# Eleven matmuls of a tile of zeros in TensorE's waits of the head, and two bf16 matmuls in each pair

## The chip, the core and the metric

The kernel runs on one core of one Trainium2 chip. The metric is the device time of one execution in microseconds, as a median over runs.

## What is computed

Input x has the shape (16, 64, 32, 32): 16 images of 64 channels. Two residual blocks follow each other, each behind a group norm of 32 groups of two channels:

```
x = x + dct2d(groupnorm(x))            # 32x32 DCT over both sides
x = x + mamba(groupnorm(x), weights)
```

The second block is a state-space layer over 1024 tokens with 4 heads of 16 and a state of 32:

```
zxbcdt = u @ in_proj_w.T               # z0, x0 (gated MLP), z, xBC, dt
dt = softplus(dt + dt_bias)
xs, B, C = split(silu(conv4(xBC) + conv_b))
h = h * exp(dt * A) + dt * x * B       # scan over 1024 tokens
y = C . h + D * x
y = rmsnorm(y * silu(z)) * norm_w
out = concat(silu(z0) * x0, y) @ out_proj_w.T
out = out * sigmoid(relu(mean(out) @ se_w1 + se_b1) @ se_w2 + se_b2)
```

## The kernel before

Two images make a pair (128 partitions = 2 x 64 channels), and there are eight pairs. Every engine has one program written out by hand; semaphores join them. Data are f32, so a product on TensorE runs as two loads and two matmuls in the trace; only the decay differences (`diff`, L1075) and `decay_to` (L1050) are bf16 products.

**Head.** For pair 0 alone: TensorE's first DCT (`dct1`, L926) waits for VectorE's transposed x and for the constants; the norm's group averages (`norm`, L913 and L914) wait for VectorE's statistics; the second DCT (`dct2`, L932) waits for VectorE's transpose `ht`; VectorE turns the result, adds the residual and takes statistics (L468, L445, L396, L399); `norm2` averages them; POOL raises to the power -0.5; ScalarE writes the normed u (L737). From u come `project_dt` (L940), `project_z0` (L950), `project_x0` (L955), `project_z` (L960) and `sums`. SP sends four shifted copies of u into uu (L258 to L261), which the convolution `project_xbc` reads (L970, L971). The copies go through the same queue as the constant rows `lrow` and `rrow`, issued before them.

**A pair.** `step(n)` does the scan of pair n and, between its parts, the norms, DCTs and projections of pair n+1. The 1024 tokens are 8 chunks of 128. `diff(n, v)` makes decay exponents in one of four PSUM banks, ScalarE takes exp (L802), VectorE or POOL multiplies by C.B (L590, L361), and `main` multiplies by x (`main_rows`, L1087, 8 products of 64x32 for half a chunk). `main(n, range(0, 2))` runs chunks 0 and 1, each with the diff of chunk v+4 ahead of it. `state_y(n, 1)` (L1037, 32x32 tiles) adds what enters a chunk from the state, into the bank `ba[:, 1]`; before that it waits for `o_ready`, ScalarE's sums over the pair before (L825), which read this bank. Behind it come `norm2(m)` for pair n+1, the gates of the pair before, chunks 2 and 3, `main_late`, chunks 4 and 5, and the projections of pair n+1.

The last pair runs a written-out order of its own, with `keep_busy` (L909), ten products of the identity, in its waits.

The order on all engines is that of the code. SP's queue is in order too.

Of the kernel before, what the change touches and what calls it, by code (L numbers as in the profile page):

```python
# [24 lines left out]
P = 2 * CH  # L25
# [40 lines left out]
def later(m, by=1):  # L66

    return m >= by
# [17 lines left out]
def build(nc, x, const, weight, lrows, rrows, hrows, out):  # L86
# [3 lines left out]
    with ExitStack() as ctx:  # L90
        def sb(name, shape, dt=F32):
            return ctx.enter_context(nc.sbuf_tensor(name, shape, dt))

        def ps(name, shape):
            return ctx.enter_context(nc.psum_tensor(name, shape, F32))
# [39 lines left out]
        lrow = sb("lrow", [DROWS, UNITS, CHUNK], BF16)  # L135
        head_rows = sb("head_rows", [DROWS, CH], BF16)
        rrow = sb("rrow", [DROWS, HEADS, UNITS, CHUNK], BF16)
# [5 lines left out]
        st_dec = sb("st_dec", [P, STATE, SUBS])  # L143
# [18 lines left out]
        ba = ps("ba", [P, 2, HALF])  # L162
# [26 lines left out]
        def by_head(t):  # L189
# [3 lines left out]
        const_loaded, weight_loaded, rows_loaded = sem("const_loaded"), sem("weight_loaded"), sem("rows_loaded")  # L193
# [29 lines left out]
        o_done, o_ready, mean_ready, se1_done, se1_ready, se2_done, se_exp, se_step, res_ready = (  # L223
            sem(n) for n in ("o_done", "o_ready", "mean_ready", "se1_done", "se1_ready", "se2_done", "se_exp",
                             "se_step", "res_ready"))
        res_free = [sem(f"res_free{i}") for i in range(2)]
# [93 lines left out]

        @block.gpsimd
        def _(pool):
            nc.gpsimd.memset(rms_eps[:, :], RMS_EPS)
            nc.gpsimd.memset(mhalf[:, :], -0.5).then_inc(res_free[0], 16)
            nc.gpsimd.memset(st_dec[:, :, :], 0.0).then_inc(res_free[1], 16)
            nc.gpsimd.memset(e_ch[:, 0:SUB], 0.0)
            nc.gpsimd.memset(uu[:, :, :], 0.0).then_inc(zeroed, 1)
            pool.wait_ge(zeroed, 1)

            def norm(m, g):  # L330

                pool.wait_ge(var_ready, 2 * m + g + 1)
                nc.gpsimd.tensor_tensor(gs[g][:, 2:3], gs[g][:, 1:2], mhalf[:, 0:1], ALU.pow).then_inc(rstd_ready, 1)  # L333

            def residual(m, p):
                pool.wait_ge(dct_ready, m + 1)
                x1_new = x1[m % 3]
                nc.gpsimd.tensor_tensor(x1_new[:, :], x_in[p][:, :], x1_new[:, :], ALU.add).then_inc(x1_ready, 1)  # L338

            def x_dt(n):  # L340

                pool.wait_ge(gate_ready, n + 1)
                for b in range(2):
                    pool.wait_ge(xd2_ready, 2 * n + b + 1)
                    for odd in range(2):
                        at = odd * (2 * HDIM + HDIM)
                        nc.gpsimd.tensor_tensor(xdt[:, b, :, :, at:at + HDIM], turned_x(b)[:, :, odd::2, :],  # L347
                                                per_head(g_dt[:, :], b)[:, :, odd::2, :], ALU.mult)\
                            .then_inc(xdt_ready, 1)

            def direct_add(n, s):

                cols = slice(s * HALF, (s + 1) * HALF)
                pool.wait_ge(xd_ready, 2 * n + 2)
                pool.wait_ge(t1_ready, 2 * n + s + 1)
                nc.gpsimd.tensor_tensor(td[:, cols], td[:, cols], e_ch[:, cols], ALU.add).then_inc(td_ready, 1)  # L356

            def main(n, v):

                pool.wait_ge(l_ready, CHUNKS * n + v + 1)  # L360
                nc.gpsimd.tensor_tensor(gmat[v][:, :, :, :], gmat[v][:, :, :, :],  # L361
                                        cbs[:, :, v, :].unsqueeze(2).to_broadcast([P, 2, HEADS, SUB]), ALU.mult)\
                    .then_inc(gp_ready, 1)

            def step(n, p):
                norm(n + 1, 0)
                x_dt(n)
                residual(n + 1, 1 - p)
                main(n, 3)
                norm(n + 1, 1)  # L370
                direct_add(n, 0)
                main(n, 7)
                direct_add(n, 1)

            norm(0, 0)
            for b in range(2):
                nc.gpsimd.memset(ct[b][:, :], 0.0)
            nc.gpsimd.memset(bt[:, :, :, :, :], 0.0)
            nc.gpsimd.memset(xdt[:, :, :, :, :], 0.0).then_inc(zeroed, 1)
            pool.wait_ge(zeroed, 2)  # L380
            norm(0, 1)
            step(0, 0)
            for n in range(1, PAIRS - 1):
                step(n, n % 2)
            x_dt(PAIRS - 1)
            main(PAIRS - 1, 3)
            direct_add(PAIRS - 1, 0)
            main(PAIRS - 1, 7)
            direct_add(PAIRS - 1, 1)
# [510 lines left out]

        @block.tensor
        def _(pe):
            pe.wait_ge(const_loaded, 16)
            mm = nc.tensor.matmul

            def keep_busy(times):

                for _ in range(times):
                    mm(bb[:, 0, 0:P], C["ident"], C["ident"], start=True, stop=True)  # L909

            def norm(m, g):
                pe.wait_ge(mv_ready, 2 * m + g + 1)
# [3 lines left out]
            def norm1(m):  # L916
                norm(m, 0)

            def norm2(m):
                norm(m, 1)  # L920

            def dct1(m):
                pe.wait_ge(wt_ready, m + 1)
                pe.wait_ge(bt1_ready, 2 * m)
                for s in range(2):
                    last = mm(fa[:, s, :], C["dct"], wt[:, s * HALF:(s + 1) * HALF], start=True, stop=True)  # L926
                last.then_inc(dct1_done, 1)

            def dct2(m):
                pe.wait_ge(ht_ready, m + 1)  # L930
                for s in range(2):
                    last = mm(fa[:, s, :], C["dct"], ht[:, s * HALF:(s + 1) * HALF], start=True, stop=True)  # L932
                last.then_inc(dct2_done, 1)
# [158 lines left out]
            def main(n, chunks):  # L1092

                for i in chunks:
                    if i + 4 < CHUNKS:
                        diff(n, i + 4)
                    if i == 0:
                        pe.wait_ge(zeroed, 1)
                        pe.wait_ge(xdt_ready, 4 * n + 4)
                    if i % (CHUNKS // 2) == 0:  # L1100
                        pe.wait_ge(t1_ready, 2 * n + 1 + i // (CHUNKS // 2))
                    if on_pool(i):
                        pe.wait_ge(gp_ready, products_pool(n, i))
                    else:
                        pe.wait_ge(g_ready, products(n, i))
                    last = main_rows(n, i, 0)
                if i % (CHUNKS // 2) == CHUNKS // 2 - 1:
                    last.then_inc(yp0_done, 1)
# [34 lines left out]
            def step(n, p):  # L1143
                m = n + 1
                project_xbc(n, 0)
                if later(n):
                    y_squares(n - 1, 0)
                norm1(m)
                project_xbc(n, 1)
                turn(n)  # L1150
                totals(n)
                if later(n):
                    y_squares(n - 1, 1)
                cb(n, 0)
                dct1(m)
                state(n)
                cb(n, 1)
                diff(n, 0)
                dct2(m)
                diff(n, 1)  # L1160
                decay_to(n, 0)
                if later(n):
                    out_product(n - 1, 1 - p, 0)
                decay_to(n, 1)
                diff(n, 2)
                state_y(n, 0)
                if later(n):
                    out_product(n - 1, 1 - p, 1)
                diff(n, 3)
                main(n, range(0, 2))  # L1170
                state_y(n, 1)
                norm2(m)
                if later(n):
                    out_gates1(n - 1)
                main(n, range(2, 4))
                if later(n):
                    out_gates2(n - 1)
                main_late(n, 0)
                main(n, range(4, 6))
                project_dt(m)  # L1180
                project_z0(m, 0)
                project_z0(m, 1)
                main(n, range(6, 8))
                project_x0(m, 1)
                project_x0(m, 0)
                main_late(n, 1)
                project_z(m)
                sums(m)

            dct1(0)  # L1190
            norm1(0)
            dct2(0)
            norm2(0)
            pe.wait_ge(weight_loaded, 16)
            pe.wait_ge(setup_done, 8)
            project_dt(0)
# [149 lines left out]
```

## Time and profile before

| | before |
|---|---|
| median of 3 runs | 356.68 us (356.56 to 360.81) |
| the profiled execution | 356.48 us |
| its span, first to last instruction | 354.7 us |
| mean granted clock of TensorE | 0.956 |
| TensorE busy | 317.8 us (90%), 4804 matmuls |
| VectorE busy | 260.8 us (74%) |
| ScalarE busy | 203.9 us (57%) |
| POOL busy | 94.7 us (27%) |

Matmuls overlap in the trace and their ends are modelled, so a busy TensorE is not one at its peak; from the start of one to the start of the next is the better measure. A granted clock of 1.00 is 2.4 GHz, 0.50 is 1.2 GHz. L12 is line 12 of the kernel. "Issue" is time in which an engine waited for nothing that the profile shows.

### The profile page before, as it was taken

The page shows a single profiled execution, that of the slowest core. Times are in us where ns is not written, and L with a number is a line of the kernel's source. Part 1 is how long each engine was busy: PE and PEld are TensorE (multiplying, and loading weights), DVE is VectorE, ACT ScalarE, POOL GpSimd, SP SyncE. Part 2 cuts the span into 40 slices and gives each one's busy share as a digit, 9 for nine tenths or more (in the row PEclk, how much of TensorE's full clock was granted, in tenths as well). Part 3 has the DMA queues.
Part 4 walks back from the last instruction along what each step waited for, and adds up shares of the span by engine and source line. Part 5 has one row for each costly group of instructions (what it writes and reads, how often), then busy time and mean ns, then how long its engine had stood idle before and what let it go on. Part 6 is the DMA issues. An engine that isn't in the chain of part 4 may idle for free.

```text
span 354.7 us, 11089 instructions
## 1 busy us (share of the span) xinstructions
PE 317.8 (90%) x4804; PEld 181.2 (51%) x4804; DVE 260.8 (74%) x522; ACT 203.9 (57%) x345; POOL 94.7 (27%) x100
## 2 busy tenths in 40 slices
PE   2539989999899999999999999999899999997982
PEld 1214646455555556546455556455555546554650
DVE  3545597959947698888978797869947698849644
ACT  1014755577544875568546865577553875568641
POOL 2500045203440035203440144103430035203500
PEclk9858999999969999999999999999969999999997
DMA  8855120601260112702251113502250112502112
GB/s 282 189 121 155 31 71 18 167 18 26 61 169 16 33 68 61 182 15 88 54 134 58 41 61 93 151 23 80 61 122 0 36 68 63 121 18 83 24 43 118
DMA packets 21264, 28.56 MB, mean 81 GB/s; under 512 B 15328, under 2 KB 15328, under 8 KB 21216
## 3 DMA queue, kind: packets, MB, share of 16 engines
q1 hardware_dynamic: 21216, 27.86, 29.8%
q8 instruction: 38, 0.62, 0.7%
q14 instruction: 10, 0.08, 0.1%
HBM read 8.19 MB, written 4.19 MB: 35 GB/s over the span
## 4 chain that ended last, share of the span: by engine, by line
PE 71%; DVE 14%; ACT 7%; issue 5%; DMA 1%; POOL 1%; POOLq 0%; DVEq 0%; ACTq 0%
PE fa L970 8%; PE ba L1087 8%; PE fa L971 8%; PE fa L926 5%; PE fa L960 4%; PE ba L1120 4%; PE ba L1037 4%; PE ba L1131 4%; DVE ystack L610 3%; PE fa L950 3%; PE bb L1007 2%; DVE ht L460 2%; DVE st L567 2%; PE bb L996 2%; PE fa L996 2%
## 5 line engine op out<-in xcount | busy, mean ns | idle before, releaser
L1087 PE MATMUL ba<-gmat,xdt 64*32 64x64 f32 x2048 | 42.1, 228 | 3.2 <-issue 2.6
L1087 PEld LDWEIGHTS ba<-gmat,xdt 64*32 64x32 f32 x2048 | 32.6, 112 | 23.4 <-issue 22.9
L347 POOL TENSOR_TENSOR xdt<-xbt,g_dt 128x256 f32<-128x256 f32 x32 | 22.2, 723 | 69.0 <-DVE xd L559 69.0
L333 POOL TENSOR_TENSOR gs<-gs,mhalf 128x1 f32<-128x1 f32 x16 | 8.8, 548 | 111.7 <-DVE gs L407 111.7
L970 PE MATMUL fa<-uu,conv_w 128*128 128x512 f32 x64 | 34.1, 614 | 0.0
L971 PE MATMUL fa<-uu,conv_w 128*128 128x512 f32 x64 | 32.6, 591 | 0.0
L772 ACT ACTIVATE xbc<-fa,wgt 128x512 f32<-128x512 f32 x32 | 21.8, 681 | 16.2 <-PE fa L971 16.2
L737 ACT ACTIVATE u<-x,gs 128x1024 f32<-128x1024 f32 x8 | 9.9, 1241 | 32.3 <-DVE gs L412 32.3
L361 POOL TENSOR_TENSOR gmat<-gmat,cbs 128x512 f32<-128x512 f32 x16 | 20.3, 1269 | 29.8 <-ACT gmat L802 29.8
L338 POOL TENSOR_TENSOR x<-x_in,x 128x1024 f32<-128x1024 f32 x7 | 16.5, 2356 | 31.1 <-DVE x L468 31.1
L802 ACT ACTIVATE bb<-bb 128x512 f32<-128x512 f32 x32 | 18.2, 585 | 10.7 <-PE bb L1075 10.5
L610 DVE TENSOR_TENSOR ystack<-yg,ba 64x512 f32<-64x512 f32 x32 | 21.6, 675 | 2.4 <-ACT ba L821 1.8
L926 PE MATMUL fa<-wt,cst 128*128 128x512 f32 x32 | 17.2, 665 | 6.4 <-DVE wt L438 6.3
L590 DVE TENSOR_TENSOR gmat<-bb,cbs 128x512 f32<-128x512 f32 x32 | 21.0, 680 | 0.2
L356 POOL TENSOR_TENSOR td<-td,e_ch 128x512 f32<-128x512 f32 x16 | 20.3, 1271 | 0.0
L971 PEld LDWEIGHTS fa<-uu,conv_w 128*128 128x128 f32 x64 | 12.1, 189 | 15.4 <-issue 15.4
L932 PE MATMUL fa<-ht,cst 128*128 128x512 f32 x32 | 17.6, 675 | 2.6 <-DVE ht L460 2.6
L1037 PE MATMUL ba<-ct,st_t 32*32 32x64 f32 x480 | 16.6, 215 | 2.8 <-ACT o L825 2.8
L590 DVE TENSOR_TENSOR gmat<-fa,cbs 128x512 f32<-128x512 f32 x16 | 10.7, 667 | 11.0 <-ACT fa L802 11.0
L1120 PE MATMUL ba<-ysq,cst 128*128 128x512 f32 x32 | 17.0, 618 | 1.9 <-ACT ysq L813 1.9
L1007 PEld LDWEIGHTS bb<-ct,xbc 128*64 128x64 f32 x512 | 16.2, 138 | 4.8 <-issue 4.8
L808 ACT ACTIVATE td<-xbc,wgt 64x1024 f32<-64x1024 f32 x16 | 18.3, 1147 | 0.5
(149 smaller groups left out, 714.2 us busy)
## 6 DMA issues: line engine op xcount, KB each, us to landing
uu<-u SPq DMA_DIRECT2D x32, 256.0 KB, 4.0
x_in<-in_x SPq DMA_DIRECT2D x8, 512.0 KB, 5.6
ystack<-mlp SPq DMA_DIRECT2D x16, 256.0 KB, 3.6
out<-res SPq DMA_DIRECT2D x8, 512.0 KB, 2.8
rrow<-in_rrows SPq DMA_DIRECT2D x4, 512.0 KB, 8.7
ct<-xbc SPq DMA_DIRECT2D x16, 128.0 KB, 2.3
wgt<-in_weight SPq DMA_DIRECT2D x1, 803.5 KB, 7.1
cst<-in_const SPq DMA_DIRECT2D x1, 520.0 KB, 4.4
```

The costliest lines, as they stand in the source:

```text
L347: nc.gpsimd.tensor_tensor(xdt[:, b, :, :, at:at + HDIM], turned_x(b)[:, :, odd::2, :], per_head(g_dt[:, :], b)[:, :, odd::2, :], ALU.mult)\
L356: nc.gpsimd.tensor_tensor(td[:, cols], td[:, cols], e_ch[:, cols], ALU.add).then_inc(td_ready, 1)
L590: nc.vector.tensor_tensor(gmat[v][:, :, :, :], diff_banks[v % 4].rearrange("p (b h i) -> p b h i", b=2, h=HEADS), cbs[:, :, v, :].unsqueez ...
L610: nc.vector.tensor_tensor(ystack[b][r, cols], yg[r, cols], ba[r, s, :], ALU.mult)\
L772: nc.scalar.activation(xbc[b][:, s * HALF:(s + 1) * HALF], fa[:, s, :], ACT.Silu, bias=W[f"convb{b}"]).then_inc(xbc_ready, 1)
L926: last = mm(fa[:, s, :], C["dct"], wt[:, s * HALF:(s + 1) * HALF], start=True, stop=True)
L970: mm(fa[:, s, :], conv_w[:, b, 0, :], uu[:, b, s * HALF + 2:s * HALF + 2 + HALF], start=True, stop=False)
L971: mm(fa[:, s, :], conv_w[:, b, 1, :], uu[:, b, s * HALF:s * HALF + HALF], start=False, stop=True)\
L1007: last = mm(bb[t * SUB:(t + 1) * SUB, b, k * SUB:(k + 1) * SUB], xbc[b][:, steps], ct[b][:, steps], start=True, stop=True)
L1037: last = mm(ba[y_at:y_at + STATE, s, j * SUB:(j + 1) * SUB], st_t[r, q - 1, :], (ct if at == BROW[b] else xbc)[b][r, q * SUB:(q + 1) * SUB ...
L1087: last = mm(ba[r:r + 2 * HDIM, s, j * SUB:(j + 1) * SUB], xdt[steps, b, i, pair, odd * 2 * HDIM:(odd + 1) * 2 * HDIM], gmat[i][steps, b, 2 ...
L1120: mm(ba[:, s, :], C["batch"], ysq[:, s * HALF:(s + 1) * HALF], start=True, stop=True).then_inc(yss_done, 1)
```

## The change

It has three parts. In POOL's program the fill of `st_dec` with zeros goes ahead of two small ones. In TensorE's program, `zeros(times)` multiplies that tile by itself (128x512, f32) into `ba[:, 0]`, three times before the first DCT, once ahead of the second, five times ahead of `norm2(0)` and twice ahead of `project_dt(0)`: eleven in all. For the first three TensorE waits for the tile and no longer for the constants, which it waits for behind them. In a pair, `fill(n)` multiplies the bf16 tiles `lrow` and `rrow` (512 columns) into `ba[:, 1]`, once behind chunk 0 and once behind chunk 1. Nobody reads these products; `state_y(n, 1)` overwrites the bank. The last pair gets no fill.

```diff
+            nc.gpsimd.memset(st_dec[:, :, :], 0.0).then_inc(res_free[1], 16)
             nc.gpsimd.memset(rms_eps[:, :], RMS_EPS)
             nc.gpsimd.memset(mhalf[:, :], -0.5).then_inc(res_free[0], 16)
-            nc.gpsimd.memset(st_dec[:, :, :], 0.0).then_inc(res_free[1], 16)
...
         def _(pe):
-            pe.wait_ge(const_loaded, 16)
             mm = nc.tensor.matmul
+
+            def zeros(times):
+
+                none = st_dec[:, :, :].rearrange("p a k -> p (a k)")
+                for _ in range(times):
+                    mm(ba[:, 0, :], none[:, 0:P], none, start=True, stop=True)
...
+            def fill(n):
+
+                if later(n):
+                    pe.wait_ge(o_ready, 2 * n)
+                mm(ba[:, 1, :], lrow[:, 0, :], rrow[:, 0, 0:4, :].rearrange("p k i -> p (k i)"), start=True, stop=True)
...
-                main(n, range(0, 2))
+                main(n, range(0, 1))
+                fill(n)
+                main(n, range(1, 2))
+                fill(n)
                 state_y(n, 1)
...
+            pe.wait_ge(res_free[1], 16)
+            zeros(3)
+            pe.wait_ge(const_loaded, 16)
             dct1(0)
             norm1(0)
+            zeros(1)
             dct2(0)
+            zeros(5)
             norm2(0)
+            zeros(2)
             pe.wait_ge(weight_loaded, 16)
```

TensorE's program at its start, before (st_dec is the tile of zeros, wt and ht the two DCTs' inputs, mv the statistics, u the normed input):

```order
L926 MATMUL fa<-wt,cst 128x512 x2
L913 MATMUL fsm<-mv,cst 128x2
L914 MATMUL fsm<-mv,cst 128x1
L932 MATMUL fa<-ht,cst 128x512 x2
L913 MATMUL fsm<-mv,cst 128x2
L914 MATMUL fsm<-mv,cst 128x1
L940 MATMUL fsm<-u,wgt 32x256 x4
```

The same place in the changed program, where all later lines are 11 higher:

```order
L909 MATMUL ba<-st_dec 128x512 x3
L937 MATMUL fa<-wt,cst 128x512 x2
L924 MATMUL fsm<-mv,cst 128x2
L925 MATMUL fsm<-mv,cst 128x1
L909 MATMUL ba<-st_dec 128x512
L943 MATMUL fa<-ht,cst 128x512 x2
L909 MATMUL ba<-st_dec 128x512 x5
L924 MATMUL fsm<-mv,cst 128x2
L925 MATMUL fsm<-mv,cst 128x1
L909 MATMUL ba<-st_dec 128x512 x2
L951 MATMUL fsm<-u,wgt 32x256 x4
```

The matmuls of zeros stand at the end of each of TensorE's waits for another engine; nothing else changes its place.

TensorE's program of pair 1 around chunks 0 and 1, before, with what each waits for (L1075 is a diff, L1087 a chunk of main, L1037 state_y):

```order
L1087 MATMUL ba<-gmat,xdt 32x64 [waits t1_ready,g_ready,xdt_ready,zeroed]
L1087 MATMUL ba<-gmat,xdt 32x64 x7
L1075 MATMUL bb<-rrow,lrow 64x256 [waits g_ready]
L1075 MATMUL bb<-rrow,lrow 64x256 x3
L1087 MATMUL ba<-gmat,xdt 32x64 [waits g_ready]
L1087 MATMUL ba<-gmat,xdt 32x64 x7
L1037 MATMUL ba<-ct,st_t 32x64 [waits o_ready]
```

The same place in the changed program:

```order
L1098 MATMUL ba<-gmat,xdt 32x64 [waits t1_ready,g_ready,xdt_ready,zeroed]
L1098 MATMUL ba<-gmat,xdt 32x64 x7
L920 MATMUL ba<-rrow,lrow 128x512 [waits o_ready]
L1086 MATMUL bb<-rrow,lrow 64x256 [waits g_ready]
L1086 MATMUL bb<-rrow,lrow 64x256 x3
L1098 MATMUL ba<-gmat,xdt 32x64 [waits g_ready]
L1098 MATMUL ba<-gmat,xdt 32x64 x7
L920 MATMUL ba<-rrow,lrow 128x512 [waits o_ready]
L1048 MATMUL ba<-ct,st_t 32x64 [waits o_ready]
```

Two products (L920) have come in, and the wait for o_ready now stands ahead of the diff of chunk 5 too.

## Rows read from the trace of the kernel before

**Rows 1.** The page's chain that ended last: shares of the span by engine

```profile
PE 71%; DVE 14%; ACT 7%; issue 5%; DMA 1%; POOL 1%; POOLq 0%; DVEq 0%; ACTq 0%
```

**Rows 2.** That chain in order of time: start us, us on it, what

```profile
34.81 0.86 PE fa L971 x2
...
66.85 1.98 PE fa L960 x4
...
109.54 1.91 PE fa L960 x4
...
148.15 1.94 PE fa L960 x4
...
226.38 1.91 PE fa L960 x4
...
269.07 1.91 PE fa L960 x4
```

**Rows 3.** Stretches: length, busy time by engine, PEclk, DMA share, GB/s

```profile
96.00:98.00 2.00, 1.12 (x19) 0.73 (x18) 1.97 (x7) 0.24 (x1) 1.01 (x2) 0.98 0.19 59
98.00:100.00 2.00, 1.99 (x28) 1.27 (x28) 0.33 (x1) 1.00 (x1) 0.78 (x1) 0.50 0.04 8
...
256.00:258.00 2.00, 1.09 (x32) 0.61 (x32) 1.66 (x6) 0.86 (x1) 1.64 (x2) 1.00 0.04 8
258.00:260.00 2.00, 2.00 (x72) 1.89 (x72) 0.43 (x1) 1.59 (x4) 0.15 (x1) 0.58 0.29 63
...
324.00:326.00 2.00, 0.30 (x10) 0.04 (x4) 1.94 (x3) 1.95 (x4) 0.89 (x2) 1.00 0.21 82
```

**Rows 4.** Timeline, TensorE: start us, us, line, tiles, shape, count [idle before]

```profile
98.01 0.43 PE L1087 MATMUL ba<-gmat,xdt 64*32 64x64 f32 x6 [0.89 <-issue]
...
257.65 0.30 PE L1075 MATMUL bsm<-rrow,lrow 128*64 128x256 bf16 x2 [0.91 <-issue]
```

**Rows 5.** The page's DMA queues: packets, MB, share of 16 engines

```profile
q8 instruction: 38, 0.62, 0.7%
```

**Rows 6.** Timeline of the head, all engines

```profile
0.80 0.52 POOL L325 MEMSET st_dec<- 128x512 f32 x1
...
6.30 3.37 PE L926 MATMUL fa<-wt,cst 128*128 128x512 f32 x4 [6.30 <-DVE wt L438]
...
9.51 0.28 PE L913 MATMUL fsm<-mv,cst 128*128 128x2 f32 x2
...
12.58 3.66 PE L932 MATMUL fa<-ht,cst 128*128 128x512 f32 x4 [2.56 <-DVE ht L460]
...
20.74 0.59 PE L913 MATMUL fsm<-mv,cst 128*128 128x2 f32 x2 [4.50 <-DVE mv L399]
...
24.52 1.08 PE L940 MATMUL fsm<-u,wgt 128*32 128x256 f32 x8 [2.77 <-ACT u L737]
...
28.79 0.60 ACT L761 ACTIVATE z0s<-fa 128x512 f32<-128x512 f32 x1
...
33.68 1.12 PE L970 MATMUL fa<-uu,conv_w 128*128 128x512 f32 x2
```

**Rows 7.** Timeline, TensorE, the same work behind the head

```profile
48.98 1.99 PE L932 MATMUL fa<-ht,cst 128*128 128x512 f32 x4
...
60.60 0.64 PE L940 MATMUL fsm<-u,wgt 128*32 128x256 f32 x8
...
69.29 1.12 PE L970 MATMUL fa<-uu,conv_w 128*128 128x512 f32 x2
```

**Rows 8.** The tile uu up to 50 us: its last DMA issue, and times to landing

```profile
L261 SPq DMA_DIRECT2D uu<-u x1: 1307/1307/1307, 26.4 to 26.4; - x1
...
DMA to landing us min/median/max: 3.0/4.2/5.0
```

**Rows 9.** Timeline, TensorE, in pair 0: bf16 products of 512 columns, and the next group

```profile
52.43 0.41 PE L1050 MATMUL bsm<-lrow,head_rows 128*64 128x512 bf16 x2 [0.94 <-ACT e_ch L795]
52.67 0.39 PE L1075 MATMUL fa<-rrow,lrow 128*64 128x256 bf16 x4
```

## The prediction

> **What bounds the kernel now.** I read the chain of waits first, by engine: TensorE holds 71% of the span, so what is added to it or taken from it counts almost in full [rows 1]. Then the pieces of that chain in order of time, for the places where a pair's z projection (L960) starts [rows 2]. From one to the next is the period of a pair: 42.69 us from 66.85 to 109.54, 38.61 from there to 148.15, two of 39.1 each from there to 226.38, and 42.69 again to 269.07. These pairs run the same program, so two periods are about 4 us too long.
>
> The busy time by stretch says why [rows 3]. From 98 on, inside the first long period, the granted clock is 0.50, 1.2 GHz instead of 2.4; in the second it falls between 258 and 260 (mean 0.58). In the 2 us ahead of each fall TensorE worked 1.12 and 1.09 us. Idle time alone is not the reason: from 324 to 326 it worked 0.30 us and the clock stayed at 1.00. What differs is what else ran: ahead of the two falls it was small tiles (L1037 and L1087, 32 or 64 rows of the array).
>
> The idle time itself is named in the timeline: 0.89 us before 98.01 and 0.91 before 257.65, both put down to "issue", in the middle of a group of equal matmuls [rows 4]. Nothing is waited for there. Counted in TensorE's program (an f32 product is two loads and two matmuls, a bf16 product or a transpose one of each), these places are instructions 1987 and 6851, 4864 or 19 x 256 apart. The queue that carries instructions moved 38 packets and 0.62 MB, 16 KB each [rows 5]. So I read these gaps as TensorE waiting for the next block of its program.
>
> The head suffers from the low clock too. The stretch view reads 1.00 there until the first recorded change, but durations show it: the four matmuls of the first DCT took 3.37 us, those of the second 3.66, those of project_dt 1.08 [rows 6]; the same work later takes 1.99 (second DCT, of the first's size) and 0.64 [rows 7].
>
> **The change in the head.** A zero product is half a DCT: 1.69 us at the low clock (3.37 / 2); at the high one 0.86, as a product of this size holds the chain (L971, two matmuls [rows 2]). POOL fills the tile first now, so TensorE can begin by 1.3 us (0.80 + 0.52 or a little earlier [rows 6]). Three at the low clock take 5.1 us and end at 6.4, where the DCT starts now, 6.30. That the clock is up by then I take from the norm at 9.51, 3.2 us behind the first matmul of all: its two matmuls took 0.28 us, against 0.59 at 20.74. The DCT alone had raised the clock.
>
> Term by term: first DCT 3.37 to 1.99, -1.38. One zero product (0.86) in the 2.56 us wait ahead of the second DCT costs nothing; it and the earlier DCT should keep the clock up. Second DCT 3.66 to 1.99, -1.67. Five zero products (4.3 us) in the 4.50 us wait ahead of norm2 and two (1.7 us) in the 2.77 us ahead of project_dt are covered by VectorE's residual and statistics and by ScalarE's u. project_dt 1.08 to 0.64, -0.44. From its end (25.60) to the first convolution matmul (33.68) it is now 8.08 us with TensorE at work throughout. At the high clock ScalarE is the bound there: its silu of z0 ends 28.79 + 0.60 - 25.60 = 3.79 us behind project_dt, and z with the sums takes 2.44 (66.85 to 69.29 [rows 2, 7]), together 6.2, so -1.9. Sum of the head: -5.4.
>
> What is late next are the four shifted copies of u. The last is issued at 26.4 and lands at most 5.0 us later, at 31.4 [rows 8]. u comes 3.05 us earlier by the two DCTs, so they land by 28.3, and TensorE wants them at 33.68 - 5.4 = 28.3: just in time. Queueing behind the constant rows that are still being loaded would be paid one to one, up to about 1 us. Bounds for the head: -4.4 (that full 1 us) to -5.9 (no queueing, and some tenths from norm2 at the high clock, which I leave out).
>
> **The change in a pair.** A fill is one bf16 matmul of 512 columns on the full array, behind chunk 0 and behind chunk 1 of main. The trace has none of this form. Nearest is L1050, two of 512 bf16 columns onto 64 rows each, 0.24 us from their start to the next group's (52.43 to 52.67 [rows 9]). The lower end is half of it, 0.12; the upper is that time twice, 0.48, with the weight load uncovered. I take 0.24, since the array streams the same columns: 14 x 0.24 = 3.4 us (1.7 to 6.7). The Trainium skill, TensorE: Matmul & The Clock Gate (Back-to-back issue gap), gives 216 ns for 512 bf16 columns at the high clock; an estimate by it is 14 x 0.216 = 3.0 us.
>
> It is on the path. Behind the second fill stand state_y, for which VectorE's e_ch product waits, and norm2, from which u of the next pair comes. The wait on o_ready is moved ahead of chunk 1 from state_y, two groups later; were ScalarE's sum late, chunk 1 and the diff in front of it would wait with the fill, and be as late as state_y would have been.
>
> What fills can give back is the clock. A fall costs the long period less the short one, 42.69 - 38.61 = 4.08 us, less the gap of 0.89 in it: 3.2. I take both falls as gone, since 0.4 us of full-array work come to stand among the small tiles: -6.4.
>
> The gaps I leave at their sum. Eleven zero products add 44 instructions and the fills 4 a pair, so the block ends move to work that lies 44 to 72 instructions earlier. By my count two pairs get one at the start of chunk 0, where a block is used up fastest, as two pairs have 0.9 us now. The Trainium skill, Runtime: NRT & Kernel Launch (Instruction fetch mechanics), says that program comes in blocks of 16 KiB, 256 instructions, and that the cost of crossing into the next is mostly hidden. The 256 agree with these gaps; the cost does not, 0.9 us show here. By its rule there is nothing to move, and the sum is the same.
>
> **Sum**, against the profiled execution (356.48 us, of it 354.7 span; the median of the runs, 356.68, is 0.2 above): 356.48 - 5.4 + 3.4 - 6.4 = 348.1.
>
> **Rivals.** *One fall stays*, where a gap of 0.9 us now lands: 348.1 + 3.2 = 351.3. For it: the gap at 257.65 stands in the diff ahead of chunk 3 (L1075 onto bsm), with state_y, norm2 and chunk 2 between the second fill and it, so the fills are far from what runs just ahead of the fall. And five periods keep the clock without any fill, so chance of place has a part. The Trainium skill, TensorE: Matmul & The Clock Gate (What's actually happening), says the gate's window is free-running and doesn't start with the kernel; by that, moving all work 5 us ahead can bring or take a fall.
>
> *Both stay*, the fills only cost: 354.5.
>
> *The fills cost nothing*, because TensorE would have stood idle: 344.7. Against it: few pairs have idle time there.
>
> *Slower*: a tile of zeros does not raise the clock. No row here has a matmul of zeros. Then five take 8.4 us in a wait of 4.50 and two 3.4 in one of 2.77, the head is 4.6 us longer instead of 5.4 shorter, and with the falls as now it is 356.48 + 4.6 + 3.4 = 364.5. It is decided by whether the five take more than 0.9 us each.
>
> **How the numbers follow.** Forecast, no fall: 0.45 (346 to 350 by the head's bounds and most of the fill's). One fall 0.30, two 0.15, free fills 0.06, zeros at the low clock 0.04. The range, 344.5 to 354.9, takes in all but the last, and leaves out the outer part of each: about 1 in 10. A measurement of this kernel can tell about 2%, 7.1 us, from no change. Under 349.5 lie most of the forecast (0.38), the free fills and a tail of the one fall, together 0.46; over 363.8 only the last, 0.04; between them 0.50.
>
> **What would show it.** In the head: the first DCT at about 2 us, starting at 6.3 or 6.4; norm2 starting when its statistics are there (17.7), not behind zeros; the first convolution matmul at 28.3, and what it waits for. In a pair: each L920 at 0.24 us to the next start; periods of 39.1 (38.6 and two fills) and no stretch at 0.50 behind the head. The forecast is wrong if a stretch at 0.50 is left in any pair, if zero products behind the third take 1.69 us, or if periods without a fall are over 40.

## The result, and the profile after

| | changed kernel |
|---|---|
| median | 354.81 us (350.52 to 360.49, 12 runs) |
| the kernel before in the same session | 356.44 us (355.58 to 360.81, 12 runs) |
| ratio to before | 0.9899, 95% interval 0.9864 to 0.9933 |
| the profiled execution | 354.85 us, span 353.1 us |
| mean granted clock of TensorE | 0.979 |
| TensorE busy | 326.2 us (92%), VectorE 265.7 us (75%) |

So by the ratio it is about 1% faster, clear of noise but under the 2% that counts as a change; by the medians of all twelve executions it is 1.6 us faster, or 0.5%, with ranges that overlap. The two differ because all ratios here leave out executions more than 1.5% above the fastest of the same kernel, of the changed kernel four of twelve (358.6 to 360.5 us), so medians and ranges, which leave out nothing, stand beside them.

What the medians don't show is the spread: the changed kernel's executions lie 10 us apart, and the fastest, 350.5, is 4.3 us under its median. It goes with the clock: the mean granted clock is 0.989 in the execution of 350.5 us and 0.959 in that of 360.5. The profiled execution shows where the clock goes. First the chain that ended last, by engine and in order of time (start us, us on it, what), where the z projections of pairs 1 to 7 start; it answers to [rows 1, 2], and L971 is now their line:

```profile
PE 69%; DVE 16%; ACT 9%; issue 5%; POOL 0%; DVEq 0%; POOLq 0%; ACTq 0%
```

```profile
63.72 1.91 PE fa L971 x4
...
102.93 1.99 PE fa L971 x4
...
144.60 1.91 PE fa L971 x4
...
183.81 1.98 PE fa L971 x4
...
223.18 1.98 PE fa L971 x4
...
262.55 1.98 PE fa L971 x4
...
302.65 1.91 PE fa L971 x4
```

The same chain of the kernel before has two more rows that the comparison needs:

```profile
187.26 1.91 PE fa L960 x4
...
307.64 1.98 PE fa L960 x4
```

From the first convolution matmul (33.68 before, 29.81 after) through these starts to the end of the span (354.7 and 353.1), piece by piece:

| piece | before, us | after, us | difference |
|---|---|---|---|
| head, to the first convolution matmul | 33.68 | 29.81 | -3.87 |
| from there to pair 1's z projection | 33.17 | 33.91 | +0.74 |
| period of pair 1 | 42.69 | 39.21 | -3.48 |
| pair 2 | 38.61 | 41.67 | +3.06 |
| pair 3 | 39.11 | 39.21 | +0.10 |
| pair 4 | 39.12 | 39.37 | +0.25 |
| pair 5 | 42.69 | 39.37 | -3.32 |
| pair 6 | 38.57 | 40.10 | +1.53 |
| last pair, to the end | 47.06 | 50.45 | +3.39 |

The sum is -1.60. Pairs 1 and 5, the long ones of before, are short now. Pair 2 and the last pair have become long. Pair 6 is set against a short period of before; it is 0.7 us longer than pairs 4 and 5, of which a gap named below is 0.35, and the rest is not traced. The stretch view says why (length, busy time of PE, PEld, DVE, ACT, POOL, then PEclk, DMA share, GB/s); it answers to [rows 3]:

```profile
94.00:96.00 2.00, 2.00 (x82) 1.53 (x82) 1.65 (x6) 0.88 (x1) 1.66 (x2) 1.00 0.03 8
96.00:98.00 2.00, 2.00 (x82) 1.26 (x71) 0.97 (x2) 1.51 (x4) 0.55 (x2) 1.00 0.26 55
98.00:100.00 2.00, 2.00 (x37) 0.91 (x35) 1.93 (x3) 0.00 (x0) 2.00 (x2) 1.00 1.00 203
...
134.00:136.00 2.00, 1.51 (x58) 1.21 (x62) 1.05 (x3) 1.51 (x3) 1.50 (x2) 1.00 0.04 8
136.00:138.00 2.00, 2.00 (x85) 1.12 (x74) 0.76 (x2) 0.88 (x2) 1.05 (x1) 0.75 0.57 119
...
334.00:336.00 2.00, 1.79 (x22) 0.81 (x26) 0.00 (x0) 0.56 (x2) 0.00 (x0) 0.74 0.20 64
336.00:338.00 2.00, 2.00 (x60) 1.82 (x50) 0.51 (x1) 0.84 (x2) 0.00 (x0) 0.50 0.04 8
```

In pair 1, where the clock fell before 31 us behind the z projection, it is now at 1.00 from 94 to 100, 30 to 36 us behind it. But it falls in pair 2: a mean of 0.75 over 136 to 138 is half of that stretch at 0.50, so the fall is at 137.0, 34 us behind that pair's z projection. And it falls in the last pair at 335.0, which the kernel before did not. The clock's falls have not gone; they stand elsewhere.

TensorE's timeline around the fall in pair 2 (start us, us, line, tiles, shape, count, idle time before), which answers to [rows 4, 9]:

```profile
131.06 0.39 PE L920 MATMUL ba<-rrow,lrow 128*128 128x512 bf16 x1
131.38 0.24 PE L1048 MATMUL ba<-ct,st_t 32*32 32x64 f32 x1
...
134.49 0.41 PE L1086 MATMUL bsm<-rrow,lrow 128*64 128x256 bf16 x4 [0.63 <-issue]
```

The second fill takes 0.32 us to the next start and ends over 5 us ahead of the fall. The idle time put down to "issue" is one of 0.63 here; those of 0.89 and 0.91 in pairs 1 and 5 are gone. The chain in order of time has two more that the kernel before did not have there, one in pair 6 ahead of the diff of chunk 3, one in the last pair in the middle of `state_y`:

```profile
293.48 0.35 issue
...
325.83 0.81 issue
```

So the last pair's +3.39 is two things. Its first sum of squares over ysq, just ahead of the fall, starts 31.56 us behind the z projection (334.21 - 302.65) instead of 30.56 (338.20 - 307.64), and that 1.0 us has the gap of 0.81 in it. The other 2.4 us come behind that point, with the fall. The two sums of squares in the timelines, of before and of the changed kernel, both behind a wait of 1.40 us:

```profile
338.20 1.12 PE L1120 MATMUL ba<-ysq,cst 128*128 128x512 f32 x2 [1.40 <-ACT ysq L813]
...
334.21 1.35 PE L1131 MATMUL ba<-ysq,cst 128*128 128x512 f32 x2 [1.40 <-ACT ysq L813]
```

The head, from the same view of all engines, answers to [rows 6]:

```profile
1.31 5.49 PE L909 MATMUL ba<-st_dec 128*128 128x512 f32 x6 [1.31 <-POOL st_dec L323]
...
6.59 2.27 PE L937 MATMUL fa<-wt,cst 128*128 128x512 f32 x4
...
11.77 1.98 PE L943 MATMUL fa<-ht,cst 128*128 128x512 f32 x4 [1.60 <-DVE ht L460]
...
12.09 0.95 POOL L378 MEMSET bt<- 128x1024 f32 x1
...
12.41 2.46 DVE L424 TENSOR_SCALAR out_w<-wgt 128x64 f32<-128x64 f32 x2
...
12.73 2.14 DVE L426 TENSOR_SCALAR neg_b<-wgt 128x1 f32<-128x1 f32 x1
...
12.98 1.80 POOL L379 MEMSET xdt<- 128x2048 f32 x1
13.59 4.45 PE L909 MATMUL ba<-st_dec 128*128 128x512 f32 x10
...
14.95 1.25 DVE L468 STREAM_TRANSPOSE x<-fa 128x1024 f32<-128x1024 f32 x1
...
19.34 0.38 PE L924 MATMUL fsm<-mv,cst 128*128 128x2 f32 x2 [1.30 <-DVE mv L399]
...
22.71 0.64 PE L951 MATMUL fsm<-u,wgt 128*32 128x256 f32 x8 [0.94 <-ACT u L737]
```

The zeros do raise the clock: six matmuls take 5.49 us at first (0.92 each), ten take 4.45 later (0.45 each), and the DCTs take 2.27 and 1.98 us. But VectorE's transpose of the second DCT's result (L468) starts at 14.95, over 1 us behind that DCT's end. VectorE was still in its `set_up`: a line of it that writes one column (L426) took 2.14 us, and ended when POOL's fill of xdt did.

### The profile page after: what moved, and what is told of

Read it like the earlier page. It is cut to its first block, busy times and chain, and to the rows that moved or that the text cites. A ratio compares the mean times of both kernels' runs of the same rounds, so it can differ in the third digit from the quotient of the medians.

```text
span 353.1 us, 11154 instructions
## 1 busy us (share of the span) xinstructions
PE 326.2 (92%) x4833; PEld 184.0 (52%) x4840; DVE 265.7 (75%) x522; ACT 204.2 (58%) x345; POOL 94.6 (27%) x100
## 4 chain that ended last, share of the span: by engine, by line
PE 69%; DVE 16%; ACT 9%; issue 5%; POOL 0%; DVEq 0%; POOLq 0%; ACTq 0%
PE fa L981 8%; PE fa L982 8%; PE ba L1098 7%; PE ba L1048 5%; PE ba L1131 5%; PE fa L971 4%; PE fa L937 4%; PE ba L1142 4%; DVE ystack L610 3%; PE bb L1018 2%; DVE ht L460 2%; DVE st L567 2%; PE bb L1007 2%; PE fa L1007 2%; ACT o L825 2%
## 5 line engine op out<-in xcount | busy, mean ns | idle before, releaser
L1098 PEld LDWEIGHTS ba<-gmat,xdt 64*32 64x32 f32 x2048 | 31.3, 108 | 21.4 <-issue 21.0
L1098 PE MATMUL ba<-gmat,xdt 64*32 64x64 f32 x2048 | 40.2, 222 | 1.7 <-issue 1.0
L1131 PE MATMUL ba<-ysq,cst 128*128 128x512 f32 x32 | 17.9, 648 | 1.4 <-ACT ysq L813 1.4
L1048 PEld LDWEIGHTS ba<-ct,st_t 32*32 32x32 f32 x480 | 14.3, 105 | 7.5 <-issue 7.5
L1018 PE MATMUL bb<-ct,xbc 128*64 128x64 f32 x512 | 17.9, 223 | 0.2 <-ACT bt L782 0.2
```

The lines of the kernel that those rows point to most:

```text
L1018: last = mm(bb[t * SUB:(t + 1) * SUB, b, k * SUB:(k + 1) * SUB], xbc[b][:, steps], ct[b][:, steps], start=True, stop=True)
L1048: last = mm(ba[y_at:y_at + STATE, s, j * SUB:(j + 1) * SUB], st_t[r, q - 1, :], (ct if at == BROW[b] else xbc)[b][r, q * SUB:(q + 1) * SUB ...
L1098: last = mm(ba[r:r + 2 * HDIM, s, j * SUB:(j + 1) * SUB], xdt[steps, b, i, pair, odd * 2 * HDIM:(odd + 1) * 2 * HDIM], gmat[i][steps, b, 2 ...
L1131: mm(ba[:, s, :], C["batch"], ysq[:, s * HALF:(s + 1) * HALF], start=True, stop=True).then_inc(yss_done, 1)
```

## The experiments

E2, E4 and E9 have twelve executions like the changed kernel, the others six. The table has the median, range and ratio with its interval, and, of the one profiled execution of each, where pair 0's z projection starts and in which pairs the clock falls after the head (7 is the last; a fall in the final 6 us, which every kernel has, is not counted).

| kernel | median, us | ratio to before | z of pair 0 | falls in pairs |
|---|---|---|---|---|
| changed kernel | 354.81 (350.52 to 360.49) | 0.9899 (0.9864 to 0.9933) | 27.2 | 2, 7 |
| E1 zeros only | 351.2 (347.86 to 355.57) | 0.9806 (0.9748 to 0.9864) | 27.2 | 2, 3, 5, 7 |
| E2 fills only | 359.7 (354.11 to 362.76) | 1.0003 (0.9947 to 1.0059) | 31.4 | 1, 4, 5, 7 |
| E3 POOL's fills early | 355.99 (350.84 to 359.71) | 0.9867 (0.9789 to 0.9944) | 26.0 | 3, 4, 7 |
| E4 thin | 359.68 (357.62 to 363.24) | 1.0074 (1.0033 to 1.0115) | 30.5 | 2, 6, 7 |
| E5 zeros, POOL early | 351.62 (348.68 to 353.96) | 0.9796 (0.9729 to 0.9863) | 27.1 | 2, 3, 7 |
| E6 E5 and 2 late products | 350.63 (349.21 to 358.42) | 0.9767 (0.9703 to 0.983) | 25.9 | 2, 4, 6, 7 |
| E7 E5 and 4 late products | 351.54 (350.27 to 354.85) | 0.9834 (0.9768 to 0.9901) | 25.5 | 7 |
| E8 E5 and a busy last pair | 349.16 (348.56 to 355.24) | 0.9742 (0.9686 to 0.9797) | 25.5 | 3 |
| E9 E3 with the fills doubled | 357.34 (352.84 to 361.37) | 0.9965 (0.9915 to 1.0016) | 25.6 | 5, 6 |
| E10 E6 and E8 | 351.32 (347.69 to 355.36) | 0.9829 (0.9759 to 0.9899) | 25.6 | 5 |
| E11 E7 and E8 | 351.2 (349.35 to 352.84) | 0.9834 (0.9771 to 0.9896) | 27.4 | none |

### E1: the zeros without the fills

```diff
-                main(n, range(0, 1))
-                fill(n)
-                main(n, range(1, 2))
-                fill(n)
+                main(n, range(0, 2))
```

> The change without the two fills in a pair; the eleven products of zeros in the head stay. Theory A (the fills' work on the full array keeps the clock up behind chunks 0 and 1): falls of the clock come back in at least two pairs, each at 3.2 us; against the changed kernel's 354.8 the time is 354.8 - 14 x 0.33 + 3.2 to 6.4, so 353.4 to 356.6, and its head is as long as the changed kernel's (z projection at 27.2). Theory B (falls lie where an idle gap and the clock's own time happen to meet; the fills only cost their 0.33 us each): the number of falls stays at none to two and the time is 354.8 - 4.6 = 350.2, with periods of about 38.6.

Measured: 351.2, 3.6 us under the changed kernel (by the ratios 0.0093 x 357 = 3.3). The chain in order of time gives the periods, here of pairs 1 and 4, in which the clock did not fall:

```profile
62.89 1.98 PE fa L971 x4
...
101.89 1.91 PE fa L971 x4
...
185.50 1.91 PE fa L971 x4
...
224.46 1.91 PE fa L971 x4
```

39.00 and 38.96 us, against 39.21 to 39.37 with fills: two fills cost 0.2 to 0.4 us a pair, 1.5 to 2.9 in seven pairs. The profiled execution has falls in pairs 2, 3 and 5 and in the last, two more than the changed kernel's, and is the slowest of its six runs; the other five are 347.9 to 352.1. Theory B holds for the time: without the fills the kernel gains at least what they cost (the 3.3 to 3.6 us have the falls of both kernels in them). Its none to two falls this execution does not have; on the falls one execution says little, and E2 and E9 say more.

### E2: the fills without the zeros

```diff
             pe.wait_ge(res_free[1], 16)
-            zeros(3)
             pe.wait_ge(const_loaded, 16)
...
-            zeros(1)
             dct2(0)
-            zeros(5)
             norm2(0)
-            zeros(2)
```

> The change without the products of zeros; the two fills in a pair stay. Theory A (fills keep the clock up): no fall in pairs 0 to 6, head as before (z projection at 31.1), periods of 39.2: before's 356.5 + 14 x 0.33 - 2 x 3.2 = 354.7. Theory B (fills only cost, falls go where chance puts them): one or two falls are left in pairs or in the last pair, 356.5 + 4.6 - 0 to 3.2 = 357.9 to 361.1.

Measured: 359.7 against 357.0 of before in that session by the medians, a ratio of 1.0003, and a head as long as before's. Three falls stand in pairs, each about 33 us behind a z projection, and one in the last pair, more than the one or two of theory B. The time is in B's range, and its reading holds: the fills do not hold the clock.

### E3: POOL's fills ahead of its wait

```diff
-            norm(0, 0)
             for b in range(2):
                 nc.gpsimd.memset(ct[b][:, :], 0.0)
             nc.gpsimd.memset(bt[:, :, :, :, :], 0.0)
             nc.gpsimd.memset(xdt[:, :, :, :, :], 0.0).then_inc(zeroed, 1)
+            norm(0, 0)
```

> The changed kernel with POOL's fills of ct, bt and xdt moved ahead of its wait for the first statistics, so that they no longer lie beside VectorE's set_up. Theory A (VectorE's set_up took longer in the changed head, 2.14 us instead of 0.40 for a line of it, because POOL filled xdt at that time): the lines of set_up return to under 0.8 us, dct_out starts right behind the second DCT, the z projection of pair 0 starts at 25.9 instead of 27.2, and the time is 354.8 - 1.25 = 353.5. Theory B (set_up is slow for another reason, for example it waits for its constants): set_up is as late as in the changed kernel and the time stays at 354.8.

The timeline of its head:

```profile
12.65 0.15 DVE L426 TENSOR_SCALAR neg_b<-wgt 128x1 f32<-128x1 f32 x1
...
13.79 1.25 DVE L468 STREAM_TRANSPOSE x<-fa 128x1024 f32<-128x1024 f32 x1 [0.89 <-PE fa L943]
...
18.17 0.38 PE L924 MATMUL fsm<-mv,cst 128*128 128x2 f32 x2 [0.21 <-DVE mv L399]
```

L426 takes 0.15 us instead of 2.14, VectorE's transpose waits for the DCT and no longer for itself, and norm2 starts 1.17 us earlier; the z projection of pair 0 is at 26.0 instead of 27.2. Theory A of the head is shown. The Trainium skill, SBUF — State Buffer (Who interferes with whom), says that VectorE and POOL share one pair of ports, that a `tensor_scalar` may take it, and that whichever comes second waits for the whole instruction of the other; an operation with two SBUF inputs is not held by a POOL instruction that only writes. These rows agree in the main: the `tensor_scalar` lines waited, and the products of two tiles just before them (L420) took 0.85 us for four in the changed kernel, with POOL's fills of ct and bt beside them, and 0.85 in E3 without. But the wait held for more than one instruction: the first of these lines (L424) starts at 12.41, during the fill of bt, and ends at 14.87, behind the fill of xdt.

The time did not show the 1.2 us: 355.99 by the median, with an interval that holds both answers. The profiled execution has one fall more than the changed kernel's, which is the likely reason, and the stretch view holds a surprise:

```profile
172.00:174.00 2.00, 2.00 (x57) 1.39 (x60) 1.96 (x7) 0.50 (x1) 1.28 (x2) 1.00 0.04 10
174.00:176.00 2.00, 2.00 (x100) 1.64 (x95) 0.66 (x2) 1.89 (x4) 0.56 (x2) 0.65 0.12 25
```

The clock falls in pair 3, at 174.6, although TensorE is busy for all of both stretches and no gap stands there. The same holds for its fall in pair 4.

### E4: zeros and fills of one column

```diff
-                    mm(ba[:, 0, :], none[:, 0:P], none, start=True, stop=True)
+                    mm(ba[:, 0, 0:1], none[:, 0:P], none[:, 0:1], start=True, stop=True)
...
-                mm(ba[:, 1, :], lrow[:, 0, :], rrow[:, 0, 0:4, :].rearrange("p k i -> p (k i)"), start=True, stop=True)
+                mm(ba[:, 1, 0:1], lrow[:, 0, :], rrow[:, 0, 0, 0:1], start=True, stop=True)
```

> The changed kernel with every product of zeros and every fill cut to one column: as many instructions in the same places, hardly any work of the array. Theory A (the work of the zeros and fills sets the clock): the first DCT takes 3.37 us again, the z projection of pair 0 starts at about 31, and at least two falls stand in pairs; time 356.5 + 14 x 0.15 = 358.6 with two falls. Theory B (what moved the falls from pairs 1 and 5 to pair 2 and the last is that the ends of the program's blocks lie 44 to 72 instructions earlier): the falls stand in pair 2 and the last pair as in the changed kernel, none in pairs 1 and 5.

The timeline of TensorE:

```profile
6.61 3.75 PE L937 MATMUL fa<-wt,cst 128*128 128x512 f32 x4 [3.86 <-DMA cst<-in_const]
...
136.96 0.41 PE L1086 MATMUL bsm<-rrow,lrow 128*64 128x256 bf16 x4 [1.05 <-issue]
...
296.32 0.41 PE L1086 MATMUL bsm<-rrow,lrow 128*64 128x256 bf16 x4 [0.66 <-issue]
```

In the head it is the work that counts: the first DCT takes 3.75 us, and the z projection of pair 0 starts at 30.5 instead of 27.2. In the pairs the instructions count: the gaps of before in pairs 1 and 5 are gone, and gaps stand in pairs 2 and 6, the first ahead of the very instruction that waited 0.63 us in the changed kernel. In E4 as in the kernel before the two gaps are 4800 loads and matmuls apart; the other 64 of the prediction's 4864 are waits in TensorE's program, which the trace doesn't list. And the gap of pair 2 has 3216 loads and matmuls ahead of it (within two) in the changed kernel and in E1, E3 to E8, E10 and E11, although E1 has no fills and so other instructions at that place. So the gap goes with the count of instructions, as the prediction read it. Both theories are part right: falls stand in pairs 2, 6 and 7, as B says for 2 and 7, and the time, 359.68, is near A's.

### E5 to E7: the same products, later

E5 is E1 and E3 together. E6 and E7 put one and two products of 512 columns ahead of the diffs of chunks 6 and 7, in the bank that the diff writes next; E7's edit against E5:

```diff
+                if v >= 6 and n + 1 < PAIRS:
+                    for _ in range(2):
+                        mm(diff_banks[v % 4], lrow[:, 0, :], rrow[:, 0, 0:4, :].rearrange("p k i -> p (k i)"), start=True, stop=True)
                 diff_v = diff_banks[v % 4].rearrange("p (b h i) -> p b h i", b=2, h=HEADS)
```

> The products of zeros in the head and POOL's early fills of ct, bt and xdt, without the fills in the pairs. Theory A (the parts add: zeros about -4, early fills -1.2, fills +3.5 to 4.6): the z projection of pair 0 starts at 26.0, periods without a fall are 38.9, and the time is 351.2 - 1.2 = 350.0. Theory B (a shorter head only moves the falls about): the median stays at 351 or above, though the head is 1.2 us shorter.

> The same as the kernel with zeros and early POOL fills, with one bf16 product of 512 columns ahead of the diffs of chunks 6 and 7 in each pair (into the bank that the diff then writes), in the stretch of small tiles, some 30 us behind a z projection, where every fall of a pair has been seen so far. Theory A (the clock falls there for lack of work on the full array, and the fills of the change stood 2 to 3 us too early): no fall in pairs 0 to 6, all periods within 0.3 of 39.5, time 350.0 + 4.6 less the falls that the kernel without them has (3 to 7), so 347 to 352, with a narrower spread. Theory B (two products a pair are too little, wherever they stand): falls stay, and the time is 350.0 + 4.6 = 354.6, about that of the kernel with fills behind chunks 0 and 1 and early POOL fills.

> The same with two products of 512 columns ahead of each of the two diffs, so twice the work. Theory A (work on the full array in that stretch holds the clock): no fall in pairs 0 to 6 and periods of 39.8; time 350.0 + 28 x 0.25 less 3 to 7, so 350 to 354. Theory B: falls stay, 350.0 + 7 = 357 or more.

E5 came to 351.62, so its early POOL fills added nothing to E1 that can be measured; in its profiled execution the clock also fell once in the head (z at 27.1). E6 had falls in the profiled execution, its second slowest; four of its six runs are 349.2 to 350.8, two are 355 and 358. E7 had no fall in pairs 0 to 6 of its profiled execution, its six runs lie between 350.3 and 354.9, and its mean clock is 0.983 or more in every one; two of the six, 354.1 and 354.9, are over 2 us above the rest, and no trace shows from what. In time E7 equals E5, so the products paid for themselves and no more. Pair 2 in E7, by stretches:

```profile
131.00:133.00 2.00, 1.37 (x22) 0.58 (x22) 1.91 (x7) 0.61 (x1) 1.39 (x2) 1.00 0.05 12
133.00:135.00 2.00, 2.00 (x49) 1.18 (x52) 0.00 (x0) 0.82 (x3) 0.40 (x1) 1.00 0.17 37
135.00:137.00 2.00, 1.89 (x96) 1.27 (x87) 0.69 (x1) 1.07 (x3) 0.86 (x1) 1.00 0.75 164
```

and its gap there in the timeline:

```profile
132.92 0.30 PE L1095 MATMUL ba<-gmat,xdt 64*32 64x64 f32 x4 [0.63 <-issue]
```

The gap is as long as the changed kernel's and the clock stays at 1.00. With E3 this parts the two: a fall needs no gap, and a gap makes no fall by itself.

### E8: the last pair's wait

```diff
             main(PAIRS - 1, range(4, 8))
+            keep_busy(5)
             y_squares(PAIRS - 1, 0)
```

> The kernel with zeros and early POOL fills and, in the last pair, five products of the identity in TensorE's 1.4 us wait ahead of the last pair's first sum of squares. Theory A (the fall in the last pair, seen at 335 to 343 in the profile of every kernel with fills or zeros so far, comes from this wait): no fall in the last pair, a tail of about 47 behind its z projection instead of 50.3, time 350.0 - 3.3 = 346.7. Theory B (it comes from the small tiles ahead of the wait): the fall stays and the time is 350.0 to 350.5.

The timeline shows the five products in the place of the 1.40 us wait for ysq, and the wait gone:

```profile
329.48 1.38 PE L914 MATMUL bb<-cst 128*128 128x128 f32 x10
330.88 1.12 PE L1131 MATMUL ba<-ysq,cst 128*128 128x512 f32 x2
```

In the last pair the clock does not fall until 343.1, near the end, and from the last z projection to the end the kernel takes 48.0 us against 50.1 in E5. The time is 349.16, the lowest median of all. It is the only kernel whose whole interval lies more than 2% under before, and that interval lies under the changed kernel's; against E1, E5 to E7, E10 and E11 it overlaps and is not told apart. No kernel with these products (E8, E10, E11) has a fall in the middle of the last pair. Of the ten profiles without, all but those of the kernel before and E9 have one.

### E9: the fills doubled in the change's own places

```diff
-                mm(ba[:, 1, :], lrow[:, 0, :], rrow[:, 0, 0:4, :].rearrange("p k i -> p (k i)"), start=True, stop=True)
+                for _ in range(2):
+                    mm(ba[:, 1, :], lrow[:, 0, :], rrow[:, 0, 0:4, :].rearrange("p k i -> p (k i)"), start=True, stop=True)
```

> The changed kernel with POOL's fills early and each fill behind chunk 0 and chunk 1 done twice: four products of 512 columns a pair, as many as in the run with doubled late products, but in the change's own places. Theory A (the place decides: the falls come 31 to 34 us behind a z projection and these products end 2 to 3 us before): falls stay in one to three of the pairs, time 356.0 + 14 x 0.2 = 358.8, some executions over 360. Theory B (the amount decides, wherever it stands): no fall in pairs 0 to 6, a narrow spread and 351 to 353.

Measured: 357.34, some runs over 361, and falls in pairs 5 and 6. The first of them, by stretches:

```profile
252.00:254.00 2.00, 2.00 (x57) 1.39 (x45) 1.48 (x5) 0.00 (x0) 0.43 (x1) 1.00 0.03 8
254.00:256.00 2.00, 2.00 (x109) 1.89 (x111) 0.91 (x3) 1.65 (x3) 1.37 (x2) 0.90 0.00 0
256.00:258.00 2.00, 2.00 (x27) 0.91 (x18) 1.14 (x2) 0.74 (x2) 1.18 (x1) 0.50 0.65 135
```

Twenty-eight products as in E7, the same form, and the falls stay. The times say it too: the interval of the ratio, 0.9915 to 1.0016, lies above E7's (0.9768 to 0.9901) and E11's (0.9771 to 0.9896). Theory A: it is the place. TensorE is busy throughout here too, with the 64x32 tiles of main.

### E10 and E11: both together

> Zeros, early POOL fills, one 512-column product ahead of the diffs of chunks 6 and 7 (14 in all), and the five products of the identity in the last pair's wait. Theory A (the two savings add: the late products take away most falls of the pairs, the identity products the fall of the last): 350.6 - 2.2 = 348.4 with some executions three to six higher where a fall stays. Theory B (each only moves the falls elsewhere): 350 to 351.

> The same with two products ahead of each of the two diffs (28 in all). Theory A: no fall behind the head in any execution, so the narrowest spread of all: 39.6 a pair, a tail of 47.8 to 48.1, time 350.3 to 351.5 less 0 to 2, so 349.5. Theory B (the last pair's fall is not touched by the identity products but by where the clock's steps lie): a fall stays in the last pair and the time is 351.5.

E10 is E6 with E8's line, E11 is E7 with it. E11's profiled execution has one fall in the head and none from there to its end, as theory A said, and its spread, 3.5 us, is the narrowest; but its median, 351.2, is theory B's and not A's 349.5. Four late products cost 0.63 us a pair by E7's periods (182.47 to 222.10, 39.63, against 38.96 to 39.00 in E1), 4.4 us in all. E7 differs from E5, and E11 from E8, by these products alone: 351.54 against 351.62, and 351.2 against 349.16, with intervals that overlap. So the falls that they prevent are worth about their price or somewhat less, on the mean of the executions; that is an estimate from medians. E10 is 351.32, nearest to B's 350 to 351, and not told apart from E6 or E8.

## Why the prediction missed, point by point

The forecast was 348.1, the measurement 354.81. In the profiled execution the sum was to be -8.4, and is -1.6.

**"I take both falls as gone ...: -6.4" is the step that failed.** The two falls did leave pairs 1 and 5 (-3.48 and -3.32), but a fall in pair 2 (+3.06 with its gap) and one in the last pair (2.4 of its +3.39) took their place. Its reason failed as well: "0.4 us of full-array work come to stand among the small tiles". In all thirteen profiles, the kernel before among them, each fall in pairs 0 to 6 lies 31 to 34 us behind that pair's z projection, in chunks 2 to 5 and `main_late` or at the start of the next `project_dt`; the fills end about 28 us behind it (131.38 - 102.93). Doubled there, they left two falls (E9); the same amount some 2 us later, 29 to 31 us behind it, left none in pairs 0 to 6 of the profiled executions of E7 and E11. Why the clock falls in this stretch in some pairs and not in others stays open. The prediction had this argument, "the fills are far from what runs just ahead of the fall", and gave it to the rival with one fall left (351.3). That rival was the better reading, and one of both falls staying (354.5) gave the nearest number, in part by luck: it has the head 1.5 us too short.

**A term was missing: the last pair.** It gets no fill, so the sum held it at its old length, and no rival spoke of it. The 1.40 us wait for ysq has a part in its fall, as the three kernels with products in its place have none; it is not enough by itself, as before and E9 had it and no fall. The rest of this pair's loss is the gap of 0.81 that came to lie in it.

**"Sum of the head: -5.4" was mis-sized; it measured -3.9.** Zeros raised the clock as said, and `project_dt` took its 0.64 us. The first DCT started at 6.59 instead of 6.3 to 6.4 and took 2.27 us instead of 1.99, since the clock rose during it: three zeros at the low clock took 5.49 us, not 5.1, and the constants came only then. The second took 1.98 as forecast. The largest part is the step to norm2, forecast for 17.7 and seen at 19.34: "covered by VectorE's residual and statistics" took VectorE's own work at its old length, but with the head earlier POOL's fills met `set_up`. E3 gave 1.2 us of it back. From project_dt's end to the convolution 6.46 us stand against the 6.2 of the forecast. The copies of u, "just in time", were not put to the test, since the convolution's start was 1.5 us later than forecast.

**"14 x 0.24 = 3.4" for the fills was near.** The row says 0.32 to the next start for the second fill (the first of each pair left no matmul record in this trace), the periods 0.2 to 0.4 us for the two of a pair where 0.48 was forecast, or 1.5 to 2.9 for all, and E1's time 3.3 to 3.6, falls included. The rival in which they cost nothing fell with that.

**"The gaps I leave at their sum"** came out near: 0.63, 0.35 and 0.81 are 1.8 us, as 0.89 and 0.91 were (the kernel before has a smaller one of 0.40 in pair 4 besides). Their place did not: not at the start of chunk 0, but ahead of chunk 3 in pairs 2 and 6 and in the last pair. That they move with the instructions held (E4). The Trainium skill, Runtime: NRT & Kernel Launch (Instruction fetch mechanics), calls the cost of a block's end mostly hidden; most ends show nothing here, but up to 1.05 us does (E4).

**Slower, because zeros don't raise the clock**: fell in the rows of the head, and E4 shows the other side, a head without that work.

The Trainium skill, TensorE: Matmul & The Clock Gate (What's actually happening), calls the gate's window free-running. The falls that change pairs from kernel to kernel, and the 10 us between executions of the changed kernel, are what that would give; no run here sets the gate against the program on purpose. How much full-array work the weak stretch needs stays open too: two products a pair were too few in the profiled executions of E6 and E10, four sufficed in those of E7 and E11.

## What to carry to other kernels

Filler work for the clock belongs into the microseconds just ahead of the fall, and a busy TensorE is no sign that the place is safe: take the starts of all falls relative to the loop, over several executions and variants, before choosing it. Weigh its price, here 0.6 us a pair for four products, against how often the fall comes (E7 gained nothing over E5); products in waits that cost nothing, of zeros in the head and of the identity in the last pair, were the better bargain. And when one engine's work moves earlier, ask what the others will then do at the same time: a POOL fill beside VectorE's `set_up` took back 1.2 us.

## What the runs showed that was not expected

The clock fell with TensorE busy 2.00 of 2.00 us in the stretches ahead (E3, E9), where 64x32 tiles ran, while the prediction had still looked for idle time beside them. A gap of 0.63 us in the same pair and stretch left it at 1.00 with four full-array products nearby (E7). A VectorE instruction that writes one column, 0.15 us alone, took 2.14 us beside a POOL fill (E3). And the median hid much: the fastest executions of the changed kernel and of before in one session, 350.52 and 355.58 us, are 5.1 us apart, the medians 1.6.
